# Layer 0's query up-projection: weights regrouped from 96-row halves into 128 + 64 rows with a shared block, and a signal for each load

## The chip, the cores and the metric
The kernel runs on one core of one Trainium2 chip. The metric is the device time of one execution in microseconds (us). The kernel before took 1444.69 us, the median of 3 runs (1442.62 to 1454.98). The execution that the profiler recorded took 1441.48 us, with a span of 1439.6 us from its first to its last instruction.

## The reference, cut to what matters
The model has two layers on x (128 tokens, width 512): cross-attention, attention or mixer, and feed-forward in each. The change touches only the first operation, the cross-attention of layer 0, and there only how the queries are made. With n = layernorm(x):

```
q_latent = n @ W_dq                    # 128 x 512 @ 512 x 192  -> 128 x 192
q_nope   = q_latent @ W_uq             # 192 x (16 heads * 128)
q_rope   = rope(q_latent @ W_qr)       # 192 x (16 heads * 64); the kernel stores each head's
                                       # 64 columns and their swapped twin: 192 x (16 * 128)
q_abs    = q_nope @ W_uk (per head)    # then scores against 9 gathered context rows per token
```

The contraction length of both up-projections is 192, which is more than the 128 partitions, so each is done in two accumulating matmuls per head. The keys come from 9 rows of ctx_2048 per token, gathered by an index that is computed from the segment ids.

## The kernel before, in words
The program is written engine by engine (`build`, from L133 on): SP issues most loads, POOL computes some differences and issues the gathers, PE, ACT and DVE do the work, and each has its own fixed order of instructions with waits on semaphores. `pe_s`, `act_s` and `dve_s` count named steps of PE, ACT and DVE; `loads` (also `L`) has one semaphore for each group of loads, raised by 16 when a load has landed. Nothing is planned at run time: what stands ahead of a waiting instruction on its engine goes first, what stands behind it waits too.

**The start.** SP (L293 to L325) issues, in this order and without any wait: x, cst, two small loads of the segment ids, dq, uq, qr, uk, kr, kvc, uv, wv, three 256 KB tiles of the context (L314), wo and cols. All go through one hardware queue (q1). uq and qr are 192 x 2048 matrices cut into two halves of 96 rows; each lies as 96 partitions x 4096 numbers (16 KB in a row, 1536 KB in all). uk, uv and wv are 128 partitions x 2048 (8 KB in a row, 1024 KB). dq is 128 partitions x 768. Group `l0x_a` is dq and uq, group `l0x_b` is qr and uk.

POOL waits for the index (DVE, L1348) and then issues nine gathers of the context (L482, 256 KB each, rows of 2 KB) and nine of the rotary table (L486, 64 KB each), on a software queue (q0).

**PE around the change** (L578 to L632): transposes of the normalized x (L528); wait for `l0x_a` and for xT; the latent, 2 halves of 96 x 4 chunks (L586, 8 matmuls; the profile counts two records for one f32 matmul); wait for DVE's copy `qc0` of the latent (L1350); the nope queries, 16 heads x 2 matmuls (L594); wait for `l0x_b`; the rope queries, 16 x 2 matmuls (L601); q_abs, 16 matmuls (L609); then, once all nine context gathers have landed (`gathered`), 36 transposes of the gathered rows (L528), of which the seventh row group waits for ACT's half of the q_abs copy (`qa0`); then the key compression (L632, step kc), and the first `fill` (L572), which is work of layer 1 put into PE's gaps.

**DVE and ACT around the change.** DVE copies the latent, half of the nope queries (L1319), multiplies the rope queries (L1356), copies half of q_abs (L1361), then five of the nine transposed row groups (L1367). ACT copies the other half of the nope queries, then waits for the load of wv and rounds it (`wv_h`), and only then takes the other half of q_abs and four of the row groups (all L1061). POOL forms `wv_l` from `wv_h` (L496), ahead of the fills.

After this SP's next loads wait for steps of the attention (S0, PT0, x1 and so on), so they keep their place relative to the work.

Of the kernel before, what the change touches and what calls it, by code (L numbers as in the profile page):

```python
# [31 lines left out]
P = 128  # L32
D = 512
KC = D // P
H = 16
# [21 lines left out]
NEG = 1.0e30  # L57


L0X_W = dict(dq=0, uq=768, qr=4864, uk=8960, kr=11008, kvc=11136, uv=11648, wo=13696)  # L60
L0X_T = dict(g=21888, gT=26496, g2=31104, qn=32256, qr=34304, qa=36352,
             kcT=768, kcb=8320, kr=1920, krT=3072, krm=4864, vm=6016, vneg=7168,
             kb=26496, s=32256, pT=21888, ocT=23936, ohT=28288)
# [69 lines left out]
def build(nc, A, out):  # L133
    with ExitStack() as st:
# [27 lines left out]
        xT = sb("xT", [P, KC, P])  # L162
        cst = sb("cst", [P, 721])
        ones = sb("ones", [P, P])
        cols = sb("cols", [P, 204])
# [7 lines left out]
        pk = st.enter_context(nc.psum_tensor("pk", [P, 8, 512], F32))  # L173
# [9 lines left out]
        def R(off, *shape, rows=P):  # L183
            n = 1
            for s in shape:
                n *= s
            v = big[0:rows, off:off + n]
            if len(shape) == 1:
                return v
            names = "abcd"[:len(shape)]  # L190
            return v.rearrange(f"p ({' '.join(names)}) -> p {' '.join(names)}",
                               **dict(zip(names, shape)))

        rows0 = R(L0A_W["rows"], 4 * D)
# [22 lines left out]
        gathered = sem("gathered")  # L217
        gathered2 = sem("gathered2")
        loads = {n: sem("ld_" + n) for n in (
            "x cst seg l0x_a l0x_b l0x_c l0x_d l0x_o cols rows0 wv l0a_a l0a_b l0a_c l0a_d l0a_o w1 w2 w3 l1x_w l1x_kv "  # L220
            "ctx0 ctx1 l1a_q l1a_k l1a_o router shared shared_d").split()}
        gate_up_in = [sem(f"ld_gate_up{s}") for s in range(SLOTS)]
        down_in = [sem(f"ld_down{s}") for s in range(SLOTS)]
# [66 lines left out]
        L = loads  # L290
# [4 lines left out]
        def _(sp):  # L295
            def load(dst, name, group):
                sp.dma_start(dst, A[name]).then_inc(L[group], 16)
# [3 lines left out]
            sp.dma_start(seg_i[:, 0:1], A["seg"].rearrange("a t -> t a")).then_inc(L["seg"], 16)  # L301
            sp.dma_start(seg_i[:, 1:1 + P], A["seg"].broadcast_to([P, P])).then_inc(L["seg"], 16)
            w = L0X_W
            load(R(w["dq"], 768), "dq", "l0x_a")
            load(R(w["uq"], 4096, rows=96), "uq", "l0x_a")
            load(R(w["qr"], 4096, rows=96), "qr", "l0x_b")
            load(R(w["uk"], 2048), "uk", "l0x_b")
            load(R(w["kr"], 128), "kr", "l0x_c")
            load(R(w["kvc"], 512), "kvc", "l0x_c")
# [15 lines left out]
            w = L0A_W  # L325
# [27 lines left out]
            w = L1X_W  # L353
# [44 lines left out]
            w = L1A_W  # L398
# [4 lines left out]
            for b in range(2, BLOCKS):  # L403
# [7 lines left out]
                if b in (7, 9, 11, 13):  # L411
# [5 lines left out]
                    o = 2048 * ((b - 7) // 2)  # L417
# [16 lines left out]
            w = MOE_W  # L434
# [89 lines left out]
        def _(pe):  # L524
            mm = nc.tensor.matmul
# [28 lines left out]
            def bank4(b, h, rows=P, n=P):  # L554
                return pk[0:rows, b + h // 4, (h % 4) * n:(h % 4 + 1) * n]
# [22 lines left out]
            w, t = L0X_W, L0X_T  # L578
            pe.wait_ge(L["cst"], 16)
            turn_x(0, 0)  # L580
            pe.wait_ge(L["l0x_a"], 32)
            pe.wait_ge(*dve_s["xT0"])
            wdq = R(w["dq"], KC, 192)
            for h in range(2):
                for c in range(KC):
                    m = mm(pk[0:96, 1, h * P:(h + 1) * P], wdq[:, c, h * 96:(h + 1) * 96], xT[:, c, :],  # L586
                           start=(c == 0), stop=(c == KC - 1))
            m.then_inc(*pe_s.done("q_latent0"))
            pe.wait_ge(*dve_s["qc0"])
            qc = R(w["dq"], 2, P, rows=96)  # L590
            wuq = R(w["uq"], 2, 2048, rows=96)
            for h in range(H):
                for c in range(2):
                    m = mm(bank4(2, h), wuq[:, c, h * P:(h + 1) * P], qc[:, c, :], start=(c == 0), stop=(c == 1))  # L594
            m.then_inc(*pe_s.done("q_nope0"))
            pe.wait_ge(L["l0x_b"], 32)
            wqr = R(w["qr"], 2, 2048, rows=96)
            for h in range(H):
                b = (6 + h // 4) % 8
                for c in range(2):  # L600
                    m = mm(pk[:, b, (h % 4) * P:(h % 4 + 1) * P], wqr[:, c, h * P:(h + 1) * P], qc[:, c, :],  # L601
                           start=(c == 0), stop=(c == 1))
            m.then_inc(*pe_s.done("q_rope0"))
            pe.wait_ge(*dve_s["qn0"])
            pe.wait_ge(*act_s["qn0"])
            wuk = R(w["uk"], H, P)
            qn = R(t["qn"], H, P)
            for h in range(H):
                m = mm(bank4(2, h), wuk[:, h, :], qn[:, h, :], start=True, stop=True)  # L609
# [5 lines left out]
            for j in range(WIN):  # L615
# [6 lines left out]
                for c in range(KC):  # L622
                    m = turn(pk[:, (6 + j) % 8, c * P:(c + 1) * P], g[:, j, c * P:(c + 1) * P])
# [6 lines left out]
            for j in range(3):  # L630
                for c in range(KC):
                    m = mm(pk[:, j, 0:384], wkvc[:, c, :], gT[:, 3 * j:3 * j + 3, c, :],  # L632
                           start=(c == 0), stop=(c == KC - 1))
# [5 lines left out]
            for j in range(WIN):  # L639
                m = mm(pk[:, 3 + j // 3, (j % 3) * P:(j % 3 + 1) * P], kcT[:, j, :], R(w["kr"], P), start=True, stop=True)  # L640
# [3 lines left out]
            kr = R(t["kr"], WIN, P)  # L644
# [11 lines left out]
            for b in range(NB):  # L656
                o = pk[:, b // 4, (b % 4) * WK:(b % 4 + 1) * WK]
# [643 lines left out]
        def _(dve):  # L1301
# [9 lines left out]
            def step(ins, name):  # L1311

                ins.then_inc(*dve_s.done(name))
                dve.wait_ge(*dve_s[name])
# [32 lines left out]
            link(V.tensor_scalar(sc[:, 9:10], sc[:, 8:9], -8.0, 0.0, ALU.add, ALU.max))  # L1347
            step(V.tensor_scalar(idx[:, :], jrow, sc[:, 9:10], None, ALU.add), "idx")  # L1348
            dve.wait_ge(*pe_s["q_latent0"])
            step(V.tensor_copy(R(w["dq"], 2 * P, rows=96), pk[0:96, 1, 0:2 * P]), "qc0")  # L1350
            two("q_nope0", t["qn"], 2, key="qn0")
            dve.wait_ge(*pe_s["q_rope0"])
            qr = R(t["qr"], NB, H, TB)
# [440 lines left out]
def _chunks(a, p=P):  # L1794

    k, n = a.shape
    return np.ascontiguousarray(a.reshape(k // p, p, n).transpose(1, 0, 2)).reshape(p, -1)


def _swapped(a):  # L1800

    return np.concatenate([a, a[..., 32:], a[..., :32]], axis=-1)
# [89 lines left out]
```

## Time and profile before
| | before |
|---|---|
| median of 3 runs | 1444.69 us (1442.62 to 1454.98) |
| the profiled execution | 1441.48 us, span 1439.6 us |
| PE busy | 1282.5 us, 89% of the span |
| DVE, ACT, POOL busy | 53%, 35%, 17% |
| share of the chain that ended last | PE 72%, DVE 9%, issue 8%, DMA 4% |
| mean granted clock of TensorE | 0.953 |

The chain is followed back from the last instruction: each step is what released the one after it. "Issue" is time in which an engine waited for nothing that the profile shows. A DMA's time to landing runs from its issue on the queue to its last semaphore count. In views by stretch, the DMA share is the mean busy share of the 16 DMA engines (it can pass 1.00 slightly), and GB/s what they moved.

### The profile page before, as it was taken

What the parts mean: (1) busy time and instruction counts of PE and PEld (TensorE: products, weight loads), DVE (VectorE), ACT (ScalarE), POOL (GpSimd) and SP (SyncE); (2) the same over time, 40 slices, a digit from 0 to 9 for tenths busy, and PEclk for the clock granted to TensorE, in tenths of its full rate; (3) what the DMA queues carried; (4) which work ended last, traced back from release to release, by engine and by line L of the source; (5) the groups of instructions that cost most, each with busy time, mean ns of one, the idle gap of its engine ahead of it and who ended that gap; (6) DMA issues with size and microseconds to landing.
All of it is one profiled execution on the core that took longest, in us unless ns stands there. A gap on an engine that the chain in (4) does not pass through costs nothing.

```text
span 1439.6 us, 26941 instructions
## 1 busy us (share of the span) xinstructions
PE 1282.5 (89%) x12218; PEld 942.7 (65%) x12218; DVE 761.6 (53%) x566; ACT 505.4 (35%) x700; POOL 246.2 (17%) x109
## 2 busy tenths in 40 slices
PE   4999989998879999999999999878999996868765
PEld 4876777786756666667677677566878775755211
DVE  1634758994645555533333333467989986253101
ACT  0220455772112223222222222156777773012000
POOL 5320215761033222312112111000000000000000
PEclk9999989999989999999999999979999998878988
DMA  9677434343223343332242241396766650552796
GB/s 252 230 306 304 161 110 146 110 132 133 80 88 117 140 153 117 118 144 90 95 168 89 99 150 59 142 367 253 281 237 224 220 188 28 213 222 88 304 418 248
DMA packets 50642, 252.88 MB, mean 176 GB/s; under 512 B 6096, under 2 KB 7632, under 8 KB 27936
## 3 DMA queue, kind: packets, MB, share of 16 engines
q1 hardware_dynamic: 43760, 237.72, 44.4%
q10 hardware_dynamic: 5760, 10.49, 2.1%
q0 software_dynamic: 1008, 2.95, 0.6%
q8 instruction: 96, 1.57, 0.4%
q14 instruction: 18, 0.15, 0.0%
HBM read 199.49 MB, written 51.64 MB: 174 GB/s over the span
## 4 chain that ended last, share of the span: by engine, by line
PE 72%; DVE 9%; issue 8%; DMA 4%; SPq 3%; ACT 1%; POOL 1%; DVEq 0%; POOLq 0%; ACTq 0%
PE pk L825 19%; PE pk L835 9%; PE pk L572 8%; PE pk L846 7%; PE pk L874 5%; PE pk L862 5%; DVE big L1628 5%; PE pk L541 4%; PE pk L549 3%; PE pk L857 2%; PE pk L782 2%; DMA big<-in_uk 2%; SPq L422 2%; DMA big<-in_moe 1%; SPq L425 1%
## 5 line engine op out<-in xcount | busy, mean ns | idle before, releaser
L1610 DVE TENSOR_REDUCE big<-pk 128x4 f32<-128x2048 f32 (+1 forms) x100 | 224.9, 2249 | 293.0 <-PE pk L846 293.0
L1061 ACT ACTIVATE big<-pk 128x512 f32<-128x512 f32 (+4 forms) x134 | 79.0, 602 | 462.4 <-PE pk L835 153.5
L1628 DVE TENSOR_TENSOR big<-big 128x2048 f32<-128x2048 f32 x97 | 222.3, 2292 | 32.3 <-ACT big L1241 20.0
L1225 ACT ACTIVATE big<-pk,cols 128x512 f32<-128x512 f32 (+1 forms) x100 | 67.9, 679 | 240.1 <-PE pk L825 240.1
L492 POOL TENSOR_TENSOR fill_l<-big,fill_h 128x512 fp32r<-128x512 f32 x52 | 107.5, 2077 | 145.0 <-ACT fill_h L1061 145.0
L1241 ACT ACTIVATE big<-pk 128x1536 f32<-128x1536 f32 (+2 forms) x98 | 123.8, 1263 | 0.0
L846 PE MATMUL pk<-big 32*128 32x512 f32 (+1 forms) x800 | 113.9, 639 | 7.7 <-DVE big L1610 7.7
L862 PE MATMUL pk<-big 32*128 32x128 f32 x3136 | 109.9, 274 | 8.4 <-issue 8.4
L862 PEld LDWEIGHTS pk<-big 32*128 32x128 f32 x3136 | 108.4, 190 | 12.8 <-issue 9.0
L874 PE MATMUL pk<-big 128*32 128x128 f32 x3136 | 109.1, 279 | 5.9 <-issue 4.6
L874 PEld LDWEIGHTS pk<-big 128*32 128x32 f32 x3136 | 80.9, 111 | 21.2 <-issue 8.3
L475 POOL TENSOR_TENSOR rstd<-var,mhalf 128x1 f32<-128x1 f32 (+1 forms) x8 | 4.6, 571 | 517.6 <-DVE var L1646 328.9
L516 POOL TENSOR_TENSOR ctx_l_a<-big,ctx_h_a 128x2048 fp32r<-128x2048 f32 (+1 forms) x13 | 57.2, 4397 | 203.7 <-ACT ctx_h_a L1215 203.7
L825 PE MATMUL pk<-ctx_h_a,wk_h 128*128 128x512 f32 (+1 forms) x208 | 83.0, 399 | 8.8 <-POOL ctx_l_a L516 8.8
L572 PE MATMUL pk<-wv_h,fill_h 128*128 128x512 f32 x208 | 85.5, 411 | 4.6 <-POOL fill_l L492 4.6
L1239 ACT ACTIVATE big<-pk 128x512 f32<-128x512 f32 x98 | 58.7, 599 | 82.7 <-PE pk L862 74.8
L516 POOL TENSOR_TENSOR ctx_l_b<-big,ctx_h_b 128x2048 fp32r<-128x2048 f32 x12 | 55.1, 4588 | 180.7 <-ACT ctx_h_b L1215 180.7
L572 PE MATMUL pk<-wv_h,fill_l 128*128 128x512 f32 x208 | 83.9, 403 | 0.0
L572 PE MATMUL pk<-wv_l,fill_h 128*128 128x512 f32 x208 | 83.4, 401 | 0.0
L825 PE MATMUL pk<-ctx_h_a,wk_l 128*128 128x512 f32 (+1 forms) x208 | 80.2, 386 | 0.0
L825 PE MATMUL pk<-ctx_l_a,wk_h 128*128 128x512 f32 (+1 forms) x208 | 79.7, 383 | 0.0
L825 PE MATMUL pk<-ctx_h_b,wk_h 128*128 128x512 f32 x192 | 77.6, 404 | 0.9 <-DVE big L1603 0.9
(310 smaller groups left out, 2124.8 us busy)
## 6 DMA issues: line engine op xcount, KB each, us to landing
big<-in_moe SPq DMA_DIRECT2D x32, 1024.0 KB, 15.9
big<-in_ctxT SPq DMA_DIRECT2D x24, 1024.0 KB, 6.9
k_spill<-big SPq DMA_DIRECT2D x24, 1024.0 KB, 4.6
big<-k_spill SPq DMA_DIRECT2D x24, 1024.0 KB, 4.9
big<-v_spill SPq DMA_DIRECT2D x24, 1024.0 KB, 5.3
big<-in_moe SPq DMA_DIRECT2D x32, 512.0 KB, 17.8
v_spill<-big SPq DMA_DIRECT2D x11, 1024.0 KB, 4.8
v_spill<-big SPq DMA_DIRECT2D x33, 256.0 KB, 3.3
```

Source lines behind the costliest of these rows:

```text
L492: nc.gpsimd.tensor_tensor(fill_l[i % 3][:, :, :], fill_raw[i % 3], fill_h[i % 3][:, :, :].bitcast(F32), ALU.subtract).then_inc(fill_split, 1)
L516: nc.gpsimd.tensor_tensor(ctx_l[b % 2][:, 0:nt], ctx_raw[b % 2][:, 0:nt], ctx_h[b % 2][:, 0:nt].bitcast(F32), ALU.subtract).then_inc(ctx_s ...
L572: m = mm(pk[:, fill_bank(i), :], x[i % 3][:, k // 3, :], a[:, k // 3, :], start=(k == 0), stop=(k == 3 * KC - 1), skip_group_check=True)
L825: m = mm(pk[:, 4 + i % 4, 0:n], a[:, c, gs], x[b % 2][:, 0:nt, c, :], start=(c == 0 and j == 0), stop=(c == KC - 1 and j == 2))
L835: m = mm(pk[:, 4 + i % 4, :], x[b % 2][:, kt, c, :], a[:, c, :], start=(c == 0 and j == 0), stop=(c == KC - 1 and j == 2))
L846: m = mm(pk[:, j, 0:n], qT[r, g, :], k_new[b % 2][r, g, 0:n], start=True, stop=True)
L862: m = mm(pk[:, (4 * T + j) % 7, g * P:(g + 1) * P], k_old[b % 2][r, g, kt * P:(kt + 1) * P], qT[r, g, :], start=False, stop=(g == 3), skip ...
L874: m = mm(pk[32 * j:32 * j + 32, 7, g * P:(g + 1) * P], v_old[b % 2][:, kt, 32 * h:32 * h + 32], p_T[T % 2][:, j, g * P:(g + 1) * P], start ...
L1061: return nc.scalar.activation(dst, src, ACT.Copy)
L1241: m = nc.scalar.activation(p_T[T % 2][:, 1:1 + n, :], pk[:, b1:b1 + n, :], ACT.Exp, scale=scale)
L1610: V.tensor_reduce(peak[:, b, 4 * g:4 * g + 4], pk[:, 0:4, 0:KEYS[b]], AX, ALU.max).then_inc(max_done, 1)
L1628: V.tensor_tensor(p_sum, p_sum, p_T[T % 2], ALU.add).then_inc(added, 1)
```

## The change
dq is stored with its columns 128 to 191 twice, so that it is 512 x 256 (128 partitions x 1024), and the latent is computed as two blocks of 128 columns. The second block holds latent rows 128 to 191 on partitions 0 to 63 and once more on partitions 64 to 127. The weights are cut into rows 0 to 127 and rows 128 to 191. uq and qr hold the first 128 rows (128 x 2048 each); the new load qb holds the last 64 rows of uq on partitions 0 to 63 and the last 64 rows of qr on partitions 64 to 127 (128 x 2048). For each head PE then does one matmul over 128 rows and one over 64. Four loads take the place of three, and they are signalled in four groups: `l0x_q` (dq), `l0x_a` (uq and qb), `l0x_r` (qr), `l0x_b` (uk). PE waits for dq alone before the latent, for uq and qb after `qc0`, for qr before the rope queries, and for uk before q_abs. The numbers of matmuls stay the same.

```diff
-L0X_W = dict(dq=0, uq=768, qr=4864, uk=8960, kr=11008, kvc=11136, uv=11648, wo=13696)
+L0X_W = dict(dq=0, uq=1024, qb=3072, qr=5120, uk=8960, kr=11008, kvc=11136, uv=11648, wo=13696)
...
-            load(R(w["dq"], 768), "dq", "l0x_a")
-            load(R(w["uq"], 4096, rows=96), "uq", "l0x_a")
-            load(R(w["qr"], 4096, rows=96), "qr", "l0x_b")
+            load(R(w["dq"], 1024), "dq", "l0x_q")
+            load(R(w["uq"], 2048), "uq", "l0x_a")
+            load(R(w["qb"], 2048), "qb", "l0x_a")
+            load(R(w["qr"], 2048), "qr", "l0x_r")
             load(R(w["uk"], 2048), "uk", "l0x_b")
...
             turn_x(0, 0)
-            pe.wait_ge(L["l0x_a"], 32)
+            pe.wait_ge(L["l0x_q"], 16)
             pe.wait_ge(*dve_s["xT0"])
-            wdq = R(w["dq"], KC, 192)
+            wdq = R(w["dq"], KC, 2 * P)
             for h in range(2):
                 for c in range(KC):
-                    m = mm(pk[0:96, 1, h * P:(h + 1) * P], wdq[:, c, h * 96:(h + 1) * 96], xT[:, c, :],
+                    m = mm(pk[:, 1, h * P:(h + 1) * P], wdq[:, c, h * P:(h + 1) * P], xT[:, c, :],
                            start=(c == 0), stop=(c == KC - 1))
             m.then_inc(*pe_s.done("q_latent0"))
             pe.wait_ge(*dve_s["qc0"])
-            qc = R(w["dq"], 2, P, rows=96)
-            wuq = R(w["uq"], 2, 2048, rows=96)
+            pe.wait_ge(L["l0x_a"], 32)
+            qc = R(w["dq"], 2, P)
+            wuq, wqb = R(w["uq"], H, P), R(w["qb"], H, P)
             for h in range(H):
-                for c in range(2):
-                    m = mm(bank4(2, h), wuq[:, c, h * P:(h + 1) * P], qc[:, c, :], start=(c == 0), stop=(c == 1))
+                mm(bank4(2, h), wuq[:, h, :], qc[:, 0, :], start=True, stop=False)
+                m = mm(bank4(2, h), wqb[0:64, h, :], qc[0:64, 1, :], start=False, stop=True)
             m.then_inc(*pe_s.done("q_nope0"))
-            pe.wait_ge(L["l0x_b"], 32)
-            wqr = R(w["qr"], 2, 2048, rows=96)
+            pe.wait_ge(L["l0x_r"], 16)
+            wqr = R(w["qr"], H, P)
             for h in range(H):
-                b = (6 + h // 4) % 8
-                for c in range(2):
-                    m = mm(pk[:, b, (h % 4) * P:(h % 4 + 1) * P], wqr[:, c, h * P:(h + 1) * P], qc[:, c, :],
-                           start=(c == 0), stop=(c == 1))
+                o = pk[:, (6 + h // 4) % 8, (h % 4) * P:(h % 4 + 1) * P]
+                mm(o, wqr[:, h, :], qc[:, 0, :], start=True, stop=False)
+                m = mm(o, wqb[64:128, h, :], qc[64:128, 1, :], start=False, stop=True)
             m.then_inc(*pe_s.done("q_rope0"))
+            pe.wait_ge(L["l0x_b"], 16)
...
-            step(V.tensor_copy(R(w["dq"], 2 * P, rows=96), pk[0:96, 1, 0:2 * P]), "qc0")
+            step(V.tensor_copy(R(w["dq"], 2 * P), pk[:, 1, 0:2 * P]), "qc0")
```

## Rows read from the trace of the kernel before

**Rows 1.** The page: span, and the chain that ended last by engine.
```profile
span 1439.6 us, 26941 instructions
PE 72%; DVE 9%; issue 8%; DMA 4%; SPq 3%; ACT 1%; POOL 1%; DVEq 0%; POOLq 0%; ACTq 0%
```

**Rows 2.** The chain of waits in order of time: start us, us, what.
```profile
3.99 27.86 DMA big<-in_uk
31.85 0.04 issue
31.90 7.41 PE pk L601 x64
39.31 3.59 PE pk L609 x32
...
47.21 0.70 DVE big L1367
47.91 0.09 issue
48.00 7.98 PE pk L632 x24
...
118.45 14.11 DMA big<-in_w
```

**Rows 3.** Timeline, 5 to 48 us: start us, us, engine line op.
```profile
6.00 1.09 PE L528 MATMUL pk<-cst,xn 128*128 128x128 f32 x4 [6.00 <-DVE xn L1327]
7.19 0.69 DVE L1332 COPY xT<-pk 128x512 f32<-128x512 f32 x1 [1.34 <-PE pk L528]
9.89 1.16 POOL L482 DMA_INDIRECT big<-in_ctx,idx  x1 [4.62 <-DVE idx L1348]
19.20 3.73 PE L586 MATMUL pk<-xT,big 128*96 128x128 f32 x16 [12.11 <-DMA big<-in_uq]
20.11 0.95 POOL L482 DMA_INDIRECT big<-in_ctx,idx  x1 [0.30 <-issue]
23.50 7.41 PE L594 MATMUL pk<-big 96*128 96x128 f32 x64 [0.58 <-DVE big L1350]
42.51 1.92 ACT L1061 ACTIVATE wv_h<-big 128x2048 fp32r<-128x2048 f32 x1 [10.53 <-DMA big<-in_wv]
44.33 3.02 ACT L1061 ACTIVATE big<-pk 128x512 f32<-128x512 f32 x6
44.51 4.55 POOL L496 TENSOR_TENSOR wv_l<-big,wv_h 128x2048 fp32r<-128x2048 f32 x1 [12.22 <-ACT wv_h L1061]
```

**Rows 4.** DMA issues, 0 to 80 us: KB each, median us to landing.
```profile
big<-in_uq SPq DMA_DIRECT2D x1, 1536.0 KB, 16.1
big<-in_qr SPq DMA_DIRECT2D x1, 1536.0 KB, 24.3
big<-in_dq SPq DMA_DIRECT2D x1, 384.0 KB, 8.1
big<-in_ctx,idx POOLq DMA_INDIRECT x9, 16.7
```

**Rows 5.** Stretches: us, busy of PE, PEld, DVE, ACT, POOL, PEclk, DMA share, GB/s.
```profile
8.00:12.00 4.00, 0.00 (x0) 0.00 (x0) 0.54 (x3) 0.00 (x0) 1.81 (x2) 1.00 1.02 218
32.00:36.00 4.00, 4.00 (x36) 4.00 (x37) 0.25 (x1) 0.00 (x0) 0.29 (x1) 1.00 1.02 406
44.00:50.00 6.00, 4.97 (x32) 3.81 (x31) 5.76 (x8) 4.89 (x10) 5.50 (x2) 1.00 1.03 441
```

**Rows 6.** DMA queues, 32 to 36 us: packets, MB, share of 16 engines.
```profile
q1 hardware_dynamic: 165, 1.08, 66.4%
q0 software_dynamic: 164, 0.53, 34.1%
```

**Rows 7.** PE timeline, 1156 to 1168 us, and L714 at 140 us.
```profile
1159.73 0.51 PE L862 MATMUL pk<-big 32*128 32x128 f32 x9 [1.91 <-issue]
1160.17 1.94 PE L874 MATMUL pk<-big 128*32 128x128 f32 x32
1164.07 1.08 PE L874 MATMUL pk<-big 128*32 128x128 f32 x32
...
139.99 1.16 PE L714 MATMUL pk<-big 64*128 64x128 f32 x16 [0.88 <-DVE big L1424]
```

More of the change, by code:

```diff
@@ L219, in build @@
         loads = {n: sem("ld_" + n) for n in (
-            "x cst seg l0x_a l0x_b l0x_c l0x_d l0x_o cols rows0 wv l0a_a l0a_b l0a_c l0a_d l0a_o w1 w2 w3 l1x_w l1x_kv "
+            "x cst seg l0x_q l0x_a l0x_r l0x_b l0x_c l0x_d l0x_o cols rows0 wv l0a_a l0a_b l0a_c l0a_d l0a_o w1 w2 w3 l1x_w l1x_kv "
             "ctx0 ctx1 l1a_q l1a_k l1a_o router shared shared_d").split()}
@@ L1830 @@
     p = "L0_xattn_W_"
-    a["dq"] = _chunks(I[p + "dq"])
-    a["uq"] = _chunks(I[p + "uq"], 96)
-    a["qr"] = _chunks(_swapped(I[p + "qr"].reshape(192, H, 64)).reshape(192, -1), 96)
+    dq, uq = I[p + "dq"], I[p + "uq"]
+    qr = _swapped(I[p + "qr"].reshape(192, H, 64)).reshape(192, -1)
+    a["dq"] = _chunks(cc([dq, dq[:, P:]], axis=1))
+    a["uq"], a["qr"] = uq[:P], qr[:P]
+    a["qb"] = cc([uq[P:], qr[P:]])
     a["uk"] = np.ascontiguousarray(I[p + "uk"].reshape(P, H, P).transpose(2, 1, 0)).reshape(P, -1)
```

## The prediction
> **What bounds the kernel now.** I read the page first: over the whole span the chain that ended last is PE's in 72%, a DMA's in only 4% [rows 1]. The shares are an average, so I read the chain in order of time. It begins with a DMA: from 3.99 to 31.85 us it is the load of uk, then the rope queries, q_abs, DVE's copies, and the key compression at 48.00 [rows 2]. The start of the kernel is thus bound by its queue. The chain goes on through the attention without a break, and the next DMA on it, the feed-forward weights at 118.45, is issued only after a step of the work (x1). So time won before 48.00 should move everything behind it.
>
> The timeline shows how PE meets the queue three times. It has xT at 7.88 (7.19 + 0.69) and starts the latent at 19.20, because it waits for uq, though the latent needs only dq, which landed at 2.58 + 8.1 = 10.7. Then 7.41 us of nope queries end at 30.9. Then it idles until uk lands, though the rope queries need only qr, which landed at 3.53 + 24.3 = 27.8 [rows 3, 4].
>
> The stretches show the queue itself. From 8 to 12 us, when nothing but the 96-row uq is moving, the 16 engines are fully busy and move 218 GB/s. With 128-row loads they are as busy and move 441 GB/s, or 406 GB/s together with gathers [rows 5]. So a 96-row load costs its engines twice the time per byte. This decides what the change is worth: without it only the waits would be re-ordered, and wv's landing, which ACT waits for, would hold the gain back.
>
> The Trainium skill, SBUF — State Buffer, "Door 1: The DMA port swizzle", says that partitions 0 to 63 reach only half of the write ports, and 64 to 127 the other half. By it 96 rows load one half of the ports twice as heavily as the other and take as long as 128 rows, three quarters of the rate; the trace shows half.
>
> **The change, part by part.** Bytes: the queue carries 128 KB more for dq (512 instead of 384 KB, 0.3 us at 441 GB/s), and uq + qb + qr are 3072 KB as uq + qr were. All of them now have 128 rows of 8 KB, the shape of uk, uv and wv. One more issue on SP costs 0.5 us of its queue; SP is far ahead of the data.
>
> *Latent.* dq lands at 10.7 + 0.3 = 11.0; xT is there. The 8 matmuls with 128 instead of 96 output rows stream the same 128 columns, so 3.73 us [rows 3]: these 16 records take 233 ns each, against 116 ns for the 64 of the nope queries. That is the pace of the 1.2 GHz level after a long idle, and PE has been idle before it in either kernel. It ends at 14.8. `qc0` takes from 22.93 to 23.50 in the trace, 0.57 us, and copies as many elements per row: 15.3.
>
> *Landing of uq and qb.* Their 2.1 MB start moving at about 7.8 (dq's bytes behind what is there now). The first gather is issued at 9.9 to 11.1, so until 11.5 the queue is alone: 3.7 us at 441 GB/s are 1.6 MB. Then gathers share the engines, packet for packet: 165 packets and 1.08 MB of q1 beside 164 and 0.53 MB of q0 in 4 us, 270 GB/s for q1 [rows 6]. The other 0.5 MB need 1.8 us: 13.3. The signal comes later than the mean byte, as it waits for the slowest engine: uq's 1.57 MB at 218 GB/s would be through at about 15.0 and landed at 19.2, while dq landed about 3 us after its bytes. I take 2.9: 16.2. The bounds are 15.3 (PE's own floor) and 18.4 (uq's lag of 4.2 us and a little more for two loads).
>
> *Nope queries* start at 16.2 and end at 23.6 (7.41). A 64-row matmul streams 128 columns as before, so I take no gain. The nearest row with 64-row operands is L714: 16 records in 1.16 us, 73 ns each [rows 7]; there neighbours use different halves of the rows, here every second matmul uses all of them. If all 64 records of the 64-row kind (32 matmuls) gained that, it would be 64 x 43 ns = 2.8 us. Upward: PE idles from 14.8 to 16.2. After 1.0 us of idle before the rope queries the same 64 records took 7.41 us [rows 2], at full pace; after a reported 1.91 us elsewhere 32 records took 1.94 instead of 1.08 us [rows 7]. If the nope queries start at the slow level, it costs once what the latent loses, 3.73 / 2 = 1.9 us. I take 0, as 1.4 is nearer to 1.0.
>
> The page TensorE: Matmul & The Clock Gate of the Trainium skill, Part 1, says that an idle array falls back to half rate and is released by sustained activity; by it the early latent warms PE up for nothing if the load behind it is late, and the sum would be 1.9 us less.
>
> *Rope queries, q_abs.* qr's 1.05 MB at 270 GB/s take 3.9 us more: data at 17.2, landed by 20. uk likewise by 24. Both are before PE wants them (23.6 and 31.0), so no wait: rope to 31.0, q_abs (3.59) to 34.6, against 39.31 + 3.59 = 42.9 now. That is 8.3 us.
>
> *Who is late next.* After q_abs the path is DVE's copies, 48.00 - 42.90 = 5.1 us: 39.7. Two others could end later. (1) The gathers, 9 x 256 KB = 2.36 MB. They and q1's bytes up to the middle of uv and wv (about 6.0 MB) need 8.4 MB / 0.406 = 20.6 us from 7.8: 28.4, with a lag of 1.5 landed at 30. Now the last is issued at 20.11 and lands some 16.7 us later. That is 4.6 us ahead of 34.6. (2) wv, behind which ACT's half of q_abs is queued. By bytes, 6.6 MB of q1 and 2.8 MB of q0 at 406 GB/s are 23.2 us: 31.0, landed at 32.5; now it is 42.51. ACT then needs 1.92 + 3.02 us before its last copy and some tenths more to DVE's, so wv may land up to about 34.8 without delaying anything. It has 2 us in hand. POOL's wv_l (4.55 us) moves with ACT, and PE needs it only after 7.98 us of key compression. Index, gather issue (20 us of POOL's queue) and the DVE mask work keep their length.
>
> **Sum:** -8.3 us of the profiled execution's 1441.5: 1433.2. That execution is 3.2 us below the median of the runs shown, which would give 1436.4. With so few runs I take the middle, **1435 us**.
>
> **The rivals.** *(a) The forecast,* 7 to 10 us won (10 is PE's floor: latent from 11.0, nope queries at 15.3 and qb never late): 0.60.
> *(b) Half of it.* uq and qb land at 18.4 (lag as uq's), and PE starts them slow (+1.9): q_abs ends at 34.6 + 2.2 + 1.9 = 38.7, 4.2 won, 1437.3. For it: the late landing of uq and qr against their bytes. Against it: that lag belongs to the 96-row loads; uk, with 128 rows, followed its bytes closely. 0.20.
> *(c) Slower.* The low rate belongs to the first 25 us and not to the 96 rows. Then the 128 KB more cost 0.6 us at 218 GB/s, and wv lands at 43.1. PE reaches the end of q_abs early, but ACT stands at wv with its half of q_abs queued behind, and the key compression starts at 48.0 to 48.6: 0 to 0.6 us lost, up to 1442.1, on the median's scale 1445.3. It decides if q1 stays under some 300 GB/s before the gathers begin. Against it: before uq, x, cst and dq were moved with 128 rows in the same early time and landed by 10.7. 0.10.
> *(d) More.* The 64-row matmuls overlap: 8.3 + 2.8 = 11.1 won, 1430.4. 0.06. The remaining 0.04 is for something that the whole kernel does differently (clock, spread of runs).
>
> **Range and chances.** 1430 to 1445: from (d) to (c) on the median's scale. Over 1% is what a measurement of this kernel can tell from no change, here 14.4 us. None of the cases reaches it; with the spread of the runs shown (12 us) I leave 0.08 for faster by over 1%, 0.03 for slower, 0.89 for within.
>
> **What would show it.** The latent starts near 11, and uq and qb land near 16; from 8 to 12 us the engines move about 400 GB/s. No DMA stands in the chain between the nope queries and the key compression, which starts near 39.7; behind it the stages keep their lengths and come 8 us early, to the end. (b) shows as a nope stage of over 9 us or a start past 18, (c) as 220 GB/s with 128 rows and ACT's wv_h starting near 43, (d) as up-projection stages under 7 us. The forecast is wrong above all if the gathers or wv, which only my byte count places, come last, or if a later stage takes the 8 us back.

## The result: 1.6% slower, where no measurable difference was forecast

The changed kernel takes 1469.33 us (median of 6 runs, 1467.06 to 1472.72) beside 1444.51 us for the kernel before (6 runs): ratio 1.016, 95% interval 1.0127 to 1.0193. The forecast was 1435 us, with a range of 1430 to 1445.

The loads did what was forecast. The stretches (us, busy of PE, PEld, DVE, ACT, POOL, then PEclk, DMA share, GB/s; PEld is PE's loading of weights) and the DMA issues of the changed kernel:

```profile
8.00:12.00 4.00, 1.85 (x8) 1.85 (x9) 0.54 (x3) 0.00 (x0) 1.90 (x2) 1.00 1.01 425
32.00:36.00 4.00, 4.00 (x13) 2.71 (x12) 0.00 (x0) 0.00 (x0) 0.24 (x1) 1.00 1.12 442
...
big<-in_uq SPq DMA_DIRECT2D x1, 1024.0 KB, 9.2
big<-in_qb SPq DMA_DIRECT2D x1, 1024.0 KB, 11.9
...
big<-in_wv SPq DMA_DIRECT2D x1, 1024.0 KB, 25.1
...
big<-in_dq SPq DMA_DIRECT2D x1, 512.0 KB, 7.5
...
big<-in_ctx,idx POOLq DMA_INDIRECT x9, 7.9
```

From 8 to 12 us the queue moves 425 GB/s where the 96-row load moved 218 [rows 5]. uq and qb have landed at 3.53 + 11.9 = 15.4, and a context gather lands 7.9 us after its issue instead of 16.7 [rows 4]. The time was lost behind the loads. The chain of waits of the changed kernel (start us, us, what), then its PE timeline:

```profile
3.53 11.89 DMA big<-in_qb
...
15.56 0.77 PE pk L595 x2
16.32 0.72 PE pk L596 x2
...
61.89 5.92 PE pk L611 x32
72.92 7.98 PE pk L634 x24
```

```profile
16.25 0.50 PEld L596 LDWEIGHTS pk<-big 64*128 64x128 f32 x2 [0.22 <-issue]
16.25 0.79 PE L596 MATMUL pk<-big 64*128 64x128 f32 x2
...
16.98 0.79 PE L595 MATMUL pk<-big 128*128 128x128 f32 x2
```

A matmul (two records) now takes 0.72 us, whether it runs over 128 rows (L595) or 64 (L596); it took 0.23 in [rows 2]. The 32 matmuls of the nope stage take 23.2 us instead of 7.41 and so do those of the rope stage; the key compression starts at 72.92 instead of 48.00. Nothing waits for a transfer in between. PE counts as busy the whole time, so no busy share gives this away: only the time from one matmul to the next does, and the weight loads (PEld), which sit idle before each pair (0.22 us here). The view also shows a granted clock of 1.00 (the stretch from 32 to 36 us above), and that must not be read as the fast level. The trace of this kernel has its first entry on the clock at 66.35 us, inside q_abs, and a stretch without an entry is shown as 1.00. Kernels below whose trace has entries earlier show 0.50 at this same pace.

These 24.9 us reach the end: the medians differ by 24.8. The profiled executions differ by more, 1468.8 against 1439.6 us of span, and 2.7 us of the 4.2 us more arise between 1200 and 1270 us of the kernel, where short PE stages alternate with DVE work. Two rows of the kernel before, then the same two of the changed one:

```profile
1214.71 5.42 PE L549 MATMUL pk<-big,xT 128*128 128x512 f32 x8 [0.85 <-DVE xT L1637]
1225.56 5.99 PE L549 MATMUL pk<-big,xT 128*128 128x384 f32 x16 [0.85 <-DVE xT L1332]
```

```profile
1241.31 6.69 PE L550 MATMUL pk<-big,xT 128*128 128x512 f32 x8 [0.85 <-DVE xT L1639]
1253.89 6.40 PE L550 MATMUL pk<-big,xT 128*128 128x384 f32 x16 [0.85 <-DVE xT L1334]
```

The stage itself is untouched. How long such a stage takes differs from run to run (5.42 and 6.69 us for the same 8 records); most of the profiles taken below lose 2 to 5 us there against this one profile of the kernel before.

### The profile page after: what moved, and what is told of

It is laid out like the page before. It is cut to its first block, busy times and chain, and to the rows that moved or that the text cites. A ratio compares the mean times of both kernels' runs of the same rounds, so it can differ in the third digit from the quotient of the medians.

```text
span 1468.8 us, 26943 instructions
## 1 busy us (share of the span) xinstructions
PE 1320.1 (90%) x12218; PEld 964.6 (66%) x12218; DVE 762.5 (52%) x566; ACT 505.5 (34%) x700; POOL 243.3 (17%) x109
## 4 chain that ended last, share of the span: by engine, by line
PE 77%; issue 8%; DVE 6%; DMA 5%; ACT 1%; SPq 1%; POOL 1%; DVEq 0%; POOLq 0%; ACTq 0%
PE pk L827 19%; PE pk L837 9%; PE pk L573 8%; PE pk L848 7%; PE pk L876 6%; PE pk L864 6%; PE pk L542 4%; PE pk L550 3%; DMA big<-in_moe 3%; PE pk L859 3%; DVE big L1630 2%; PE pk L784 2%; PE pk L1021 2%; PE pk L529 1%; DMA big<-in_w 1%
## 5 line engine op out<-in xcount | busy, mean ns | idle before, releaser
L864 PEld LDWEIGHTS pk<-big 32*128 32x128 f32 x3136 | 109.0, 191 | 13.3 <-issue 9.5
```

The source lines that it names most:

```text
L864: m = mm(pk[:, (4 * T + j) % 7, g * P:(g + 1) * P], k_old[b % 2][r, g, kt * P:(kt + 1) * P], qT[r, g, :], start=False, stop=(g == 3), skip ...
```

## The experiments

**Theories.** (A) PE pays when a matmul uses another number of rows than the one before it. (B) The 64-row matmul is slow in itself. (C) PE is at its slow pace, and the order doesn't matter. Each median is given beside that of the kernel before, run again in the same session; a kernel with one run has no interval, and its evidence is its trace. Line numbers move a little from kernel to kernel; the stages are always latent, nope, rope, q_abs, key compression.

### The order and the signals

*Grouped order.* In each stage all 128-row matmuls first, then all 64-row ones (in essence, for the nope stage; the rope stage likewise):

```diff
             for h in range(H):
                 mm(bank4(2, h), wuq[:, h, :], qc[:, 0, :], start=True, stop=False)
+            for h in range(H):
                 m = mm(bank4(2, h), wqb[0:64, h, :], qc[0:64, 1, :], start=False, stop=True)
```

> The changed kernel with the order of its up-projection matmuls changed: in each of the two stages the 16 matmuls over 128 rows first, then the 16 over 64 rows, all waits and loads as they are. Theory 'change of rows': in the changed kernel every matmul has another number of rows than the one before it, and PE pays about 0.49 us at each such change (0.72 us a matmul instead of 0.23). With one change in a stage instead of 31, each stage takes 7.4 to 9.5 us instead of 23.1, the key compression starts near 40 us instead of 72.9, and the kernel takes 1433 to 1438 us. Rival 'small matmul': the 64-row matmul itself is slow; then 16 of 32 still cost 0.72 us, a stage takes about 15 us and the kernel about 1452 us. Rival 'clock': PE is at the slow level because it waited, and the order does nothing: 1469 us.

Measured: 1439.74 us beside 1445.46 (ratio 0.9954, 0.9934 to 0.9974). Its PE timeline:

```profile
15.49 5.44 PE L596 MATMUL pk<-big 128*128 128x128 f32 x32 [1.93 <-DMA big<-in_qb]
20.86 3.84 PE L598 MATMUL pk<-big 64*128 64x128 f32 x32
24.62 3.84 PE L607 MATMUL pk<-big 128*128 128x128 f32 x32
...
41.12 7.98 PE L641 MATMUL pk<-big 128*128 128x384 f32 x24 [1.19 <-DVE big L1376]
```

The same 64 matmuls with 4 changes instead of 64, the one ahead of q_abs counted. From its start to the next block's, a block of 64-row matmuls takes 3.77 us like one of 128-row matmuls, so a 64-row matmul costs no more (against B). 32 records without a change take 3.59 us [rows 2], so a change costs some 0.19 us here. The nope stage began slow (5.44 us for its first block) and took 9.2 us.

In this kernel and in the one with groups of four, every head's first matmul has start=True, and heads share a PSUM bank by fours; so three of four heads lose their first half, and the queries are not the reference's. The next kernels give only the first matmul of a bank the flag. The Trainium skill, PSUM — Partial Sum Buffer, "The four PSUM rules", says why: a matmul with that flag clears the written marks of the whole zero region, so that an open group beside it is overwritten. No profile row shows it.

*The second matmul over all 128 rows*, in the alternating order, in both stages (the nope stage's line is shown):

```diff
-                m = mm(bank4(2, h), wqb[0:64, h, :], qc[0:64, 1, :], start=False, stop=True)
+                m = mm(bank4(2, h), wqb[:, h, :], qc[:, 1, :], start=False, stop=True)
```

> The changed kernel in its own alternating order, but the second matmul of each head runs over all 128 rows of the shared block (it also adds the other matrix's rows, so the queries are not the reference's). 'Change of rows': nothing changes between neighbours, 7.4 to 9.3 us a stage, key compression near 40 us. 'Small matmul': the same. 'Clock', or a cost of accumulating two matmuls of different operands: 23.1 us a stage as in the changed kernel.

Measured: 1440.86 us in one run. The PE timeline:

```profile
14.95 0.77 PE L595 MATMUL pk<-big 128*128 128x128 f32 x2 [1.28 <-DMA big<-in_qb]
15.51 0.63 PE L596 MATMUL pk<-big 128*128 128x128 f32 x2
15.94 0.64 PE L595 MATMUL pk<-big 128*128 128x128 f32 x2
...
19.62 0.39 PE L596 MATMUL pk<-big 128*128 128x128 f32 x2
19.84 0.39 PE L595 MATMUL pk<-big 128*128 128x128 f32 x2
```

It begins slow too, one matmul every 0.43 us (15.51 to 15.94), and after some 4 us goes over to one every 0.22. The trace's first entry on the clock, 1.00, stands at 19.44 us, where the pace changes. So the slow pace alone is 0.43, not 0.72, and with equal rows it ends by itself (against C as the whole cause).

*The signals alone*, on the 96-row weights of the kernel before:

```diff
-            load(R(w["dq"], 768), "dq", "l0x_a")
+            load(R(w["dq"], 768), "dq", "l0x_q")
-            load(R(w["qr"], 4096, rows=96), "qr", "l0x_b")
+            load(R(w["qr"], 4096, rows=96), "qr", "l0x_r")
...
```

> The kernel before with the separate signals alone: dq, uq, qr and uk each have their own, the weights stay 96 rows. The latent starts at 10.7 us, the nope queries at uq's landing 19.2, the rope queries at qr's 27.8, q_abs ends at 38.8 instead of 42.9. But wv still lands at 42.5 and ACT's half of q_abs is queued behind it, so the key compression starts at 47.4 to 48.0: 0 to 0.6 us won, no difference that can be measured (1441 to 1445 us). Rival: if wv's place on ACT does not hold it back, 4 us are won.

Measured: 1445.7 us beside 1445.46, ratio 1.0001 (0.9983 to 1.002).

```profile
11.49 3.73 PE L586 MATMUL pk<-xT,big 128*96 128x128 f32 x16 [4.34 <-DMA big<-in_dq]
18.50 9.81 PE L595 MATMUL pk<-big 96*128 96x128 f32 x64 [3.28 <-DMA big<-in_uq]
28.15 7.31 PE L602 MATMUL pk<-big 96*128 96x128 f32 x64
...
40.71 1.91 ACT L1063 ACTIVATE wv_h<-big 128x2048 fp32r<-128x2048 f32 x1 [11.34 <-DMA big<-in_wv]
...
47.00 9.91 PE L634 MATMUL pk<-big 128*128 128x384 f32 x24 [0.90 <-DVE big L1369]
```

PE is 3.8 us earlier at q_abs and 1.0 at the key compression, as ACT stood at wv until 40.71; and after 2 us of idle before the last transposes the key compression takes 9.91 instead of 7.98 us. That is more than the 1.0 us won.

*Groups of four heads*, 7 changes in a stage: four matmuls over 128 rows, four over 64, and so on.

> As the grouped kernel, but in groups of four heads: four 128-row matmuls, then four 64-row ones, so 7 changes of row count within a stage instead of 1 or 31. 'Change of rows': 7.4 us + 7 x 0.25 to 0.49 us = 9.2 to 10.9 us a stage (0.49 is the price at the slow clock level, half of it the guess for the fast one). 'Small matmul': 15 us.

Measured: 1460.02 us in one run; each block of four takes 2.00 us (15.16 to 17.14, and 17.14 to 19.14 for the next):

```profile
15.16 2.04 PE L596 MATMUL pk<-big 128*128 128x128 f32 x8 [1.54 <-DMA big<-in_qb]
17.14 2.07 PE L598 MATMUL pk<-big 64*128 64x128 f32 x8
```

A stage took 16.0 us, more than expected, because the pace stayed slow throughout; the first entry on the clock stands at 52.39 us, again inside q_abs. With 0.427 us a matmul (the slow pace of the all-128 kernel), four take 1.71, and a change 2.00 - 1.71 = 0.29. The changed kernel gives the same: 0.722 - 0.427 = 0.295. In both, the low level lasted until q_abs, whose matmuls all run over 128 rows; with equal rows throughout it had ended by 19.44.

### Repaired kernels

*Grouped, with one start in each bank*:

```diff
-                mm(bank4(2, h), wuq[:, h, :], qc[:, 0, :], start=True, stop=False)
+                mm(bank4(2, h), wuq[:, h, :], qc[:, 0, :], start=(h % 4 == 0), stop=False, skip_group_check=True)
```

> Grouped order again (16 matmuls over 128 rows, then 16 over 64 in each stage), but only the first matmul of each PSUM bank has start=True, the others write fresh columns without it, so that no head's first half is dropped and the queries are the reference's. 'Change of rows' and every theory of time: as the grouped kernel measured, nope stage 9.2 us (slow for its first 3.8 us), rope stage 7.5 us, key compression at 41.1, 6 to 7 us less than the kernel before (1438 to 1441 us beside 1445). If the start flags themselves cost or save time, it differs from that.

Measured: 1436.39 us beside 1444.14, ratio 0.995 (0.9931 to 0.997). This profile began the nope stage at the fast pace, and the key compression started at 39.33 (the forecast of the change had 39.7).

*The same with the old signals* (PE waits for dq, uq and qb together, and for qr and uk together):

```diff
...
-            pe.wait_ge(L["l0x_q"], 16)
+            pe.wait_ge(L["l0x_a"], 48)
...
```

> The grouped kernel with the signals of the kernel before: PE waits for dq, uq and qb together before the latent, and for qr and uk together before the rope queries. The 128-row loads alone then give: latent at 15.4, nope queries at 19.8 at full pace to 27.1, rope to 34.5, q_abs to 38.1, key compression at 43.4. So 4.6 us won against the kernel before and 2.3 us lost against the grouped one. Rival 'the signals do it': without them the gain is gone, key compression at 48.

Measured: 1441.0 us, ratio 0.9982 (0.9961 to 1.0003), so a gain in time is not shown; key compression at 45.45, 2.1 us later than expected, mostly because the nope stage began slow after 0.6 us of idle (its first block took 5.67 us, where the fast one takes 3.81). At the key compression the 128-row loads alone win 2.6 us in this profile, the signals alone 1.0 (and lose it again), both together 6.9 to 8.7. Alone, each of the two leaves the other's wait in place.

*Paired blocks.* The nope matmuls over 128 rows, then the 64-row ones of both stages in turn, then the rope ones over 128 rows; qb with its own signal:

```diff
...
+            for h in range(H):
+                m = mm(bank4(2, h), wqb[0:64, h, :], qc[0:64, 1, :], start=False, stop=True, skip_group_check=True)
...
+                mm(rope_bank(h), wqb[64:128, h, :], qc[64:128, 1, :], start=(h % 4 == 0), stop=False, skip_group_check=True)
```

> Three blocks instead of four: the 16 nope matmuls over 128 rows (which need only uq), then the 64-row matmuls of nope and rope in turn (rows 0 to 63, rows 64 to 127), then the 16 rope matmuls over 128 rows. qb has its own signal. 'Change of rows' counts only changes between 128 and 64 rows: two of them, 0.19 us each, and neighbours on different halves overlap as in the 64-row attention of the kernel before (73 ns a record): 3.6 + 4.7 + 3.6 us from about 14.1, q_abs ends at about 30. But wv lands at 33.4 and ACT's half of q_abs is queued behind it: key compression at 39.0 to 39.7. Rival 'any change of row group costs': each of the 31 changes of half costs 0.19 to 0.3 us, the middle block takes 13 us or more, key compression at 48 or later.

Measured: 1438.43 us, ratio 0.9947 (0.9927 to 0.9968).

```profile
20.62 0.27 PE L601 MATMUL pk<-big 64*128 64x128 f32 x1
20.63 0.27 PE L604 MATMUL pk<-big 64*128 64x128 f32 x1
20.74 0.27 PE L601 MATMUL pk<-big 64*128 64x128 f32 x1
20.74 0.27 PE L604 MATMUL pk<-big 64*128 64x128 f32 x1
...
24.18 3.84 PE L608 MATMUL pk<-big 128*128 128x128 f32 x32
...
34.77 1.91 ACT L1068 ACTIVATE wv_h<-big 128x2048 fp32r<-128x2048 f32 x1 [9.46 <-DMA big<-in_wv]
...
37.70 2.82 PE L529 MATMUL pk<-cst,big 128*128 128x128 f32 x12 [3.49 <-ACT big L1068]
```

Each record on the lower half starts with one on the upper half, a pair every 0.11 us: a change of half costs nothing, and the 32 matmuls take 3.8 us instead of 7.5. But q_abs ends at 31.4, and after 24 transposes PE waits 3.49 us for ACT, which stood at wv until 34.77. The key compression starts at 41.42, not at the expected 39.0 to 39.7: the first block began slow (6.18 us), and PE waited. It then takes 10.52 us instead of 7.98.

*ACT takes its half of q_abs before it waits for wv*; and, in a second kernel, *wv last*, behind the row groups too:

```diff
-            act.wait_ge(L["wv"], 16)
-            copy(wv_h[:, :, :], R(FILL["raw_v"], KC, D)).then_inc(wv_upper, 1)
             act.wait_ge(*pe_s["q_abs0"])
...
             m.then_inc(*act_s.done("qa0"))
+            act.wait_ge(L["wv"], 16)
+            copy(wv_h[:, :, :], R(FILL["raw_v"], KC, D)).then_inc(wv_upper, 1)
```

> As the paired kernel, and ACT takes its half of q_abs before it waits for wv. If wv is what holds the paired kernel, the key compression starts 5.3 us after q_abs, near 35.3 us, 12.7 us before the kernel before (about 1432 beside 1445 us). Rival: the gathers of the context (last landing near 28) or the fills behind the key compression, whose first operand now comes later than PE wants it, take it back: key compression at 35 but PE idle after it.

> The paired kernel with ACT's wait for wv and its rounding moved behind all of ACT's q_abs and row-group copies. In the paired kernel with the first reordering they still stood ahead of four copies, PE idled 2.3 us before the key compression and then ran it slow (9.7 instead of 8.0 us). Now the key compression should start 5.3 us after q_abs, near 36.5 us, PE idles 1.2 us and keeps its pace (8.0 us): 11 to 11.5 us before the kernel before, 1431 to 1435 beside 1444. Rival: the first fill then waits for wv's low part on POOL (1.9 + 4.5 + 1.3 us after ACT's copies, about 43.5), still before the key compression ends; if it is later, PE idles there and the gain stays at 8.6.

Measured: 1436.23 us, ratio 0.9929 (0.9903 to 0.9954), key compression at 37.65; and 1437.38 us beside 1446.33, ratio 0.9948 (0.9932 to 0.9965), key compression at 36.44. Both gains fell short of the expectation (35.3 and 1432 us; 36.5 and 1431 to 1435 us), each because of one step further on. In the first PE idled 2.33 us and the compression took 9.67 us. In the second it took 7.98, but the late rounding pushed POOL's subtractions onto DVE's mask work:

```profile
36.44 7.98 PE L639 MATMUL pk<-big 128*128 128x384 f32 x24 [0.90 <-DVE big L1374]
...
36.89 9.49 DVE L1382 SCALAR_TENSOR_TENSOR big<-xn,cst 128x128 f32<-128x128 f32 x9
37.62 4.55 POOL L497 TENSOR_TENSOR wv_l<-big,wv_h 128x2048 fp32r<-128x2048 f32 x1 [5.42 <-ACT wv_h L1068]
```

The nine mask operations took 9.49 us beside them; in the changed kernel, where POOL had finished most of its subtractions by then, they took 2.87. That POOL is the cause is read from this overlap, not tried. Of the 11.6 us won at the compression 9.2 are left at the next stage behind the fills (49.42; 58.57 before).

### What counts as a change, and the pace

*Rows 0 to 95 in the second matmul*, alternating with 128, in both stages:

```diff
-                m = mm(bank4(2, h), wqb[0:64, h, :], qc[0:64, 1, :], start=False, stop=True)
+                m = mm(bank4(2, h), wqb[0:96, h, :], qc[0:96, 1, :], start=False, stop=True)
```

> The changed kernel in its alternating order, but the second matmul of each head runs over rows 0 to 95 of the shared block instead of 64 rows (the queries are not the reference's). It tells what counts as a change. 'Any other number of rows': 128 and 96 alternate, 0.72 us a matmul, 23.1 us a stage. 'Halves of the array' (128 rows and 96 rows both take the whole array, 64 take one half of it): no change is paid, 7.2 to 9.3 us a stage, as with 128 rows in both.

Measured: a matmul every 0.22 us in both stages, key compression at 38.7, 1435.31 us in one run. So theory A needs narrowing: it is not another number of rows, but the step between a matmul over 96 or 128 rows and one over 64. By *the array* is meant below PE's grid of 128 x 128 multipliers; 64 rows are half of it.

*Both matmuls over 64 rows* (0 to 63 in the nope stage, as shown, 64 to 127 in the rope stage):

```diff
-                mm(bank4(2, h), wuq[:, h, :], qc[:, 0, :], start=True, stop=False)
+                mm(bank4(2, h), wuq[0:64, h, :], qc[0:64, 0, :], start=True, stop=False)
```

> The changed kernel with both matmuls of each head over 64 rows, 0 to 63 in the nope stage and 64 to 127 in the rope stage (the first matmul leaves out half of its rows, so the queries are not the reference's). 'Change of rows': no change within a stage, 7.2 to 9.3 us. 'Small matmul': 64-row matmuls on one half are slow in themselves, 23 us a stage.

Measured: 1449.12 us in one run, neither of the two. The chain of waits:

```profile
17.22 0.22 PE pk L596 x2
17.45 0.24 PE pk L595 x2
17.68 0.43 PE pk L596 x2
...
40.04 0.43 PE pk L603 x2
40.47 5.88 PE pk L611 x32
```

It begins with 0.22 us a matmul, as expected; at 17.5 us it goes over to 0.43, stays there to the end of both stages, and q_abs begins slow. Here the granted clock is on record:

```profile
32.00:36.00 4.00, 4.00 (x21) 4.00 (x20) 0.00 (x0) 1.91 (x1) 0.82 (x2) 0.50 1.09 435
```

It fell to 0.50 at 17.53 us and rose again at 44.84, inside q_abs. So 0.43 us a matmul is the 1.2 GHz level, and PE stayed there through 27 us of unbroken work, with 64 rows in use until q_abs. Why it fell is not settled: PE had idled for 1.61 us ahead of the stage, but after 1.63 us the 96-row kernel and the grouped one kept the fast pace.

*Alternating only in the rope stage*, after a grouped nope stage (an edit of the order alone):

> The nope stage grouped, the rope stage alternating as in the changed kernel. In the changed kernel the alternating stages also ran at the slow pace throughout (0.427 us for the matmul itself and 0.295 us for the change). Here the alternation begins with PE at its fast pace. If only the changes cost: 32 x 0.223 + 31 x 0.19 us (the price between blocks of the grouped kernel) = 13.0 us. If alternating itself lets PE fall back to the slow pace: it begins at 0.41 us a matmul and goes over to 0.72, between 13 and 23.1 us, and q_abs begins slow, as in the changed kernel (5.9 instead of 3.6 us).

Measured: 1438.25 us in one run.

```profile
22.85 0.49 PE L604 MATMUL pk<-big 128*128 128x128 f32 x2
23.27 0.48 PE L605 MATMUL pk<-big 64*128 64x128 f32 x2
```

A matmul every 0.418 us for the whole stage (the chain of waits has 0.42 and 0.41 by turns), 13.3 us: 0.223 + 0.195 for the change, the first of the two expectations. There is no idle ahead of this stage.

*Groups of two*, 15 changes in a stage:

> Groups of two heads, 15 changes of rows in a stage, with one start in each bank. At the slow pace the price of a change from groups of one and of four is 0.295 us each beside 0.427 us a matmul: 32 x 0.427 + 16 x 0.295 = 18.4 us a stage. At the fast pace 32 x 0.223 + 16 x 0.195 = 10.3 us. Either confirms that the price goes by the change; anything between shows PE going from one pace to the other.

Measured: 1458.97 us in one run. The first three blocks take 0.64 us (2 x 0.223 + 0.19), from the fifth on each takes 1.15 us: 2 x 0.427 + 0.296. Both prices hold. The clock fell to 0.50 at 17.11 us, after 1.29 us of idle ahead of the stage, and rose at 54.66, inside q_abs.

*The changed kernel with ten unread matmuls added*, to shorten PE's idling ahead of the nope stage:

```diff
             turn_x(0, 0)
+            for _ in range(6):
+                mm(pk[:, 7, 0:P], ident, ropeT, start=True, stop=True)
             pe.wait_ge(L["l0x_q"], 16)
...
             m.then_inc(*pe_s.done("q_latent0"))
+            for _ in range(4):
+                mm(pk[:, 7, 0:P], ident, ropeT, start=True, stop=True)
```

> The changed kernel, with ten matmuls added that nobody reads (6 after the transposes of x, 4 after the latent, into PSUM bank 7), so that PE does not idle before the nope queries. It tells how much of the 31 us is the price of the changes and how much the slow pace. If the stages only stayed slow because they began slow: both now run as the alternating rope stage measured, 0.418 us a matmul, 13.3 us each, q_abs 3.6 us, key compression near 51 and the kernel near 1447. If alternating from the start falls back to the slow pace by itself: some of the matmuls at 0.72 us again, key compression between 51 and 73.

Measured: two clusters. Three of its eight runs took 1446.95, 1447.01 and 1449.83 us, five took 1465.38 to 1468.04, so the median of 1465.46 is one of a mixture. The profiled run is of the second kind:

```profile
15.48 0.41 PE pk L600 x2
...
17.15 0.58 PE pk L600 x2
17.73 0.72 PE pk L599 x2
...
59.68 6.36 PE pk L615 x32
```

```profile
20.00:40.00 20.00, 20.00 (x56) 13.80 (x56) 1.22 (x1) 2.82 (x2) 9.84 (x11) 0.50 1.04 408
```

It starts at the 0.418 us of a fast PE and falls to 0.722 after 2 us. The granted clock of that pace is 0.50; it fell at 17.26 us and rose at 65.05, inside q_abs. No profile fell on a run of the first kind; that it stayed fast is read from its time, which is what the expectation gave for it (near 1447). The second kind does not show that alternating alone makes the clock fall, as PE still idled 1.89 us ahead of the nope stage. What it shows is that the low level did not end while the rows alternated.

*Two repaired kernels with such matmuls* (seven in the paired one with the first reordering of ACT, ten in the grouped one):

> The paired kernel in which ACT takes its half of q_abs before wv, with seven such matmuls added (6 after the transposes, 1 after the latent). There the first block ran slow (5.6 instead of 3.6 us). If the added work keeps PE at its fast pace, q_abs ends 2 us earlier, near 29.3; but wv lands at 33.5 and four of ACT's copies stand behind its rounding, so the key compression stays near 37.5: no difference in the end (1434 to 1437 beside 1444). Rival: it starts earlier and 2 us are won.

> The grouped kernel (correct start flags) with ten such matmuls added. The grouped kernel began the nope stage slow in one profile (9.2 us, key compression 41.1) and fast in another (7.5 us, 39.3). If PE's idling before it makes that difference, it now begins fast in every run: key compression at 39.3 and a median 1 us below the grouped kernel's, which these rounds can't tell (1434 to 1438 beside 1444).

Measured: 1436.4 us beside 1445.31 (ratio 0.9933, 0.991 to 0.9956) and 1434.79 us (0.9936, 0.9909 to 0.9962). In the first the q_abs stage started 15.3 us earlier than before, but the gathers became the last, and the key compression started at 38.45:

```profile
23.85 3.74 PE L620 MATMUL pk<-big 128*128 128x128 f32 x32
...
31.35 5.82 PE L529 MATMUL pk<-cst,big 128*128 128x128 f32 x36 [3.76 <-DMA big<-in_ctx,idx]
```

The second began its nope stage slow all the same (5.44 us for the first block, key compression at 40.9), so its expectation "fast in every run" failed: after the last added matmul PE still idled 2.4 us. Here the clock fell at 16.18 and was back at 19.60, in the first block: the same start as in the alternating kernel above, but with grouped rows the low level ended.

## Why the prediction was wrong, point by point

- **What bounds the start, and the queue:** right. 96-row loads at half the rate, 425 GB/s with 128 rows, dq at 10.1 (11.0 forecast), qb at 15.4 (16.2), the nope stage at 15.56. The gathers landed in time, and wv (8.35 + 25.1 = 33.5; 32.5 forecast) ahead of q_abs. Rival (c), that the low rate belongs to the early time, is out. Whether it goes by the 96 rows or by their length (16 KB, now 8 KB) no run separates.
- **The failed step: the length of the two up-projection stages, 7.41 us each, from "A 64-row matmul streams 128 columns as before, so I take no gain."** It was bounded on one side only, by L714, whose neighbours are all 64-row. No row of the kernel before alternates 64 with 128 rows, and for that order no upper bound was set. The two stages took 46.3 us instead of 14.8. The term missed two costs: a price for each change between full and half array, and the low clock, which the alternation did not let go.
- **How the excess divides.** q_abs ended at 67.8 instead of 34.6: 33.2 us late, 31.5 in the two stages, 2.3 in q_abs that began slow, less 0.6 for the earlier start. By the measured prices 64 changes (31 in each stage, one ahead of rope, one ahead of q_abs) cost 64 x 0.195 = 12.5 us at the fast pace. The slow pace adds 64 x (0.427 - 0.223) = 13.1 for the matmuls, 64 x (0.295 - 0.195) = 6.4 for the changes, and 2.3 in q_abs: 21.8. Together 34.3 for the 33.8 of stages and q_abs. So the larger part is the clock, in the stages that the change made to alternate. The two clusters of the kernel with added matmuls lie 19 us apart, which supports the second part.
- **The cold start of the nope stage,** priced at 1.9 us and set to nothing because 1.4 us of idle was nearer to 1.0: mis-sized twice. With grouped rows it came in some profiles (5.44 us for a block, after 1.93 us of idle) and not in others (3.81 after 1.63); after 0.58 us of idle both were seen too (full pace in [rows 3], 5.67 us for a block with the old signals). A range should have held it. And "once what the latent loses" holds only for grouped or equal rows: in the changed kernel the low level lasted until 66.35 us and cost the 21.8 us above.
- **The rivals.** (d) took the same rows as evidence for a gain; (b) had the slow pace, but only once and for a late load. Two figures were off without changing the outcome: PE's floor, from 15.3 on, is 42.9 - 33.7 = 9.2 us won and not 10, and the 1430.4 of (d), the lower end of the range, stands on the profiled execution's scale, which is 3.2 us below the median's. The rival on the slow side was sought in the queue, not in the instructions that the change itself adds.
- **The path behind it:** right, within what the profiles vary. The 24.9 us at the key compression are 24.8 in the medians, though single profiles gain or lose up to 6 us between 900 and 1270 us. With the order mended, the change gives the key compression at 39.33 in its profile (41.12 in that of the first grouped kernel) and 1436.39 us beside 1444.14, 7.8 us less, where 39.7 and 8.3 us had been forecast.

The Trainium skill had the rule that speaks against this change: TensorEngine Tiling (Array Packing), "Key Properties", says that changing the tiling mode, but not just the tile, drains the array. The traces agree with both: 0.195 to 0.295 us for each step between 128 and 64 rows, nothing between the two halves. That a drain is what takes this time no row shows. The prediction did not weigh the rule.

**What stays open.** Shown is that the low clock, once there, outlasts stages that alternate 128 and 64 rows, or use 64 rows alone: in five profiles it ended only inside q_abs, and with equal or grouped rows it ended early in the nope stage (at 19.44, 19.95 and 19.60 us in three of them). Not shown is what lets it fall. The alternating rope stage, without idle ahead of it, kept the fast pace for 13.3 us; the changed kernel with added matmuls, judging by their times, kept it in three runs of eight, and the changed kernel itself was near 1469 us in all six. Idle ahead of the nope stage and the kind of matmul were never varied apart. The repaired kernels (grouped, paired, ACT reordered) are all 0.5 to 0.7% faster than the kernel before, with intervals that leave out 1: 1434.79 to 1438.43 us. The differences among them are too small for these runs to tell.

## What to carry to other kernels

When a contraction is split into unequal pieces, give every matmul of a sequence the same use of the array: do all full pieces first and the half ones together, with one start flag for each PSUM bank (where PE collects its sums), and put half pieces of different row halves side by side. A layout that mends the loads can cost more on PE than it wins; price an added kind of instruction in the order in which it will run, and read the time from start to start, as the busy share hides it. Of two waits that cover each other, removing one wins little: here, at the key compression, the loads alone gave 2.6 us, the signals alone 1.0 that the next stage took back, both 7 to 9.

Check a granted clock of 1.00 against the pace of the matmuls: ahead of the first entry on the clock it says nothing.

## What was not expected of the hardware

- A step between a full-array and a 64-row matmul costs 0.195 us at the fast pace and 0.295 at the slow; 96 and 128 rows alternate for free, and 64-row matmuls on opposite halves run side by side, a pair of records every 0.11 us.
- With only 64 rows in use PE fell from 0.22 to 0.43 us a matmul (granted clock 0.50, the 1.2 GHz level), 2.1 us into the stage, and stayed there through all 23 us of it; the clock rose again inside q_abs, at 44.84 us. In the changed kernel it first rose at 66.35 us.
- A 96-row load of 16 KB rows moves 218 GB/s with all 16 engines busy, 128-row ones of 8 KB rows 425 to 441.
